# Cross-attention of eight tiles: row-tiled scores, and a context that leaves TensorE transposed

### What does this kernel compute?

```python
q = _ln((x @ Wq).reshape(b, s1, H, HD), qn_w, qn_b)
k = _ln(kv[..., :HD], kn_w, kn_b)              # 112 main keys
k_dca = _ln(kv_dca[:, :, 0], kn_dca_w, kn_dca_b)   # 16 keys
ctx = _attn(qT, k.transpose(0, 2, 1, 3), v.transpose(0, 2, 1, 3))
ctx_dca = _attn(qT, k_dca.transpose(0, 2, 1, 3), v_dca.transpose(0, 2, 1, 3))
x = x + jnp.tanh(g_xattn[0]) * ((ctx + ctx_dca) @ Wo + bo)
...
# _attn: p = softmax(q k^T * SCALE), then p @ v, head by head
# then: layer norm, up/down layers, top-k of product keys, gathered experts
```

### Which lines change?

- Scores: `k2` holds the turned keys twice, once with the even heads kept and once with the odd ones (zeros come from a scale and bias multiplied by a parity). Two heads share 32 rows. A matmul takes 32 rows of the queries and 32 rows of `k2` (256 columns: two heads), and four such row groups write four banks. GpSimd's masking goes.
- Context: a head's values (32 columns: both sides) are the stationary operand and its turned probabilities move. Four heads write four groups of 32 partitions. The context comes out transposed, in four blocks, with the sides on separate rows; its turn goes.
- Sums: a block of ones per side, in the same four column groups, gives every context element its sum in the same place. VectorE inverts all 512 columns and multiplies once.
- The projection has four blocks of rows of `w_o` instead of two, each row of `w_o` twice (once for each side), so it adds the sides. `w_o` arrives by eight transfers instead of one.
- GpSimd copies each tile's values to a fixed place (`v_now`).
- The order of the loop on TensorE, ScalarE and VectorE is new, and the first similarities and their top keys move behind the last attention step.

```diff
-        k_diag = heads_area(0, H).rearrange("p (g h) c -> p g h c", g=G)
+        RG = P // 32
+        k2 = area[:, 0:2 * G * P].rearrange("p (g a c) -> p g a c", g=G, a=2)
+        place = [(r, g, a) for r in range(RG) for g in range(G) for a in range(2)]
+        head_at = [g * HG + 2 * r + a for r, g, a in place]
...
-        v_ext = area[:, o:o + B * H * 2 * (HD + 1)].rearrange("p (b h s d) -> p b h s d", b=B, h=H, s=2)
-        o += B * H * 2 * (HD + 1)
-        ctx_part = area[:, o:o + 2 * D].rearrange("p (h s d) -> p h s d", h=H, s=2)
+        v_all = area[:, o:o + B * D * 2].rearrange("p (b h s d) -> p b h s d", b=B, h=H, s=2)
+        o += B * D * 2
+        rsum = area[:, o:o + 2 * D]
...
+        v_now = area2[:, 1536:2048].rearrange("p (h c) -> p h c", c=2 * HD)
+        side_ones = sb("side_ones", [P, 2, HD])
+        wo_sb = sb("wo_sb", [P, RG, D])
...
-            def diagonals(t):
-
-                pool.wait_ge(s("k_t_ready"), 2 * (t + 1))
-                for g in range(G):
-                    reuse(pool, "scores_ready", G * t + (g + 1 - G))
-                    pool.tensor_tensor(k_diag[:, g, :, :], k_t[:, g, :].unsqueeze(1).broadcast_to([P, HG, P]),
-                                       head_mask[:, :].unsqueeze(2).broadcast_to([P, HG, P]), ALU.mult).then_inc(s("k_diag_ready"), 1)
+            def copy_v(t):
+
+                pool.wait_ge(s("v_ready"), 2 * (t + 1))
+                reuse(pool, "pv_ps", t)
+                pool.tensor_copy(v_now[:, :, :].rearrange("p (b h) c -> p b h c", b=1),
+                                 v_all[:, bass.ds(t, 1), :, :, :].rearrange("p b h s d -> p b h (s d)")).then_inc(s("v_now_ready"), 1)
...
-                if there(t + 1):
-                    diagonals(t + 1)
+                if there(t):
+                    copy_v(t)
...
-                reuse(act, "k_diag_ready", G * t)
-                act.activation(k_t[:, :, 0:MAIN], tk[:, :, 0:MAIN], ACT.Identity, scale=wb[:, 2:3], bias=wb[:, 3:4]).then_inc(s("k_t_ready"), 1)
-                act.activation(k_t[:, :, MAIN:P], tk[:, :, MAIN:P], ACT.Identity, scale=wb[:, 4:5], bias=wb[:, 5:6]).then_inc(s("k_t_ready"), 1)
-                reuse(act, "scores_ready", G * t)
+                if at(t, 0):
+                    act.wait_ge(s("wb_k_ready"), 1)
+                reuse(act, "scores_ready", t)
+                for a in range(2):
+                    act.activation(k2[:, :, a, 0:MAIN], tk[:, :, 0:MAIN], ACT.Identity, scale=wb_k[:, a, 0:1], bias=wb_k[:, a, 1:2]).then_inc(s("k2_ready"), 1)
+                    act.activation(k2[:, :, a, MAIN:P], tk[:, :, MAIN:P], ACT.Identity, scale=wb_k[:, a, 2:3], bias=wb_k[:, a, 3:4]).then_inc(s("k2_ready"), 1)
...
-            def take_ctx(t):
-                act.wait_ge(s("ctx_t_ps"), t + 1)
-                reuse(act, "attn_ps", t)
-                act.activation(ctx_t[:, :, :].rearrange("p g c -> p (g c)"), bank[3][:, 0:D], ACT.Copy).then_inc(s("ctx_t_ready"), 1)
...
             def attention(t):
-                if there(t - 1):
-                    take_ctx(t - 1)
-                if there(t):
-                    exps(t, 1)
+                if there(t):
+                    exps(t, 0)
                 if there(t + 1):
                     take_qk(t + 1)
+                if there(t):
+                    take_prob(t, 0)
+                    exps(t, 1)
                 if there(t + 2):
                     squares(t + 2)
+                if there(t - 2):
+                    take_xn1(t - 2)
+                if there(t):
+                    take_prob(t, 1)
+                if there(t + 2):
+                    take_v(t + 2)
                 if at(t, B - 1):
                     silu_up(0, 0)
                     silu_up(0, 1)
-                if there(t):
-                    take_prob(t, 0)
-                    take_prob(t, 1)
-                if at(t, B - 1):
+                if at(t, B):
                     take_hp(0)
-                if there(t + 2):
-                    take_v(t + 2)
                 if there(t - 1) and not at(t, B):
                     norm_x1(t - 1)
-                if there(t + 1):
-                    exps(t + 1, 0)
-                if there(t - 1) and not at(t, B):
-                    take_xn1(t - 1)
...
+            dve.wait_ge(s("head_mask_ready"), 1)
+            link(dve.tensor_reduce(parity[:, :], head_mask[:, :].rearrange("p (r a) -> p a r", a=2), X, ALU.add))
+            dve.wait_ge(s("wb_in"), 16)
+            dve.tensor_tensor(wb_k[:, :, :], wb[:, 2:6].unsqueeze(1).broadcast_to([P, 2, 4]), parity[:, :].unsqueeze(2).broadcast_to([P, 2, 4]),
+                              ALU.mult).then_inc(s("wb_k_ready"), 1)
+            dve.tensor_copy(side_ones[:, :, :], side_mask[:, :].unsqueeze(2).broadcast_to([P, 2, HD])).then_inc(s("side_ones_ready"), 1)
...
-                dve.wait_ge(s("scores_ready"), G * t + g + 1)
+                dve.wait_ge(s("scores_ready"), t + 1)
...
             def take_context(t):
 
-                pv = [bank[1 + g][:, 0:HG * 2 * (HD + 1)].rearrange("p (h s d) -> p h s d", h=HG, s=2) for g in range(G)]
-                for g in range(G):
-                    dve.wait_ge(s("pv_ps"), G * t + g + 1)
-                    last = dve.reciprocal(rsum[:, g * HG:(g + 1) * HG, :], pv[g][:, :, :, SUM])
-                link(last)
-                for g in range(G):
-                    hs = slice(g * HG, (g + 1) * HG)
-                    reuse(dve, "ctx_ready", t)
-                    last = dve.tensor_tensor(ctx_part[:, hs, :, :], pv[g][:, :, :, 0:HD],
-                                             rsum[:, hs, :].unsqueeze(3).broadcast_to([P, HG, 2, HD]), ALU.mult)
-                last.then_inc(s("pv_read"), 1)
-                dve.wait_ge(s("pv_read"), t + 1)
-                reuse(dve, "ctx_t_ps", t)
-                dve.tensor_tensor(ctx_sb[:, :].rearrange("p (h d) -> p h d", d=HD), ctx_part[:, :, 0, :], ctx_part[:, :, 1, :],
-                                  ALU.add).then_inc(s("ctx_ready"), 1)
+                dve.wait_ge(s("pv_ps"), t + 1)
+                link(dve.reciprocal(rsum, bank[0]))
+                reuse(dve, "attn_ps", t)
+                dve.tensor_tensor(ctx_t[:, :, :].rearrange("p r c -> p (r c)"), bank[2], rsum, ALU.mult).then_inc(s("ctx_t_ready"), 1)
...
             def attention(t):
+                if there(t):
+                    softmax_shift(t, 0)
+                if there(t - 1):
+                    take_context(t - 1)
+                if there(t):
+                    softmax_shift(t, 1)
                 if there(t + 2):
                     bias_qk(t + 2)
                 if there(t - 1):
...
-                if there(t + 1):
-                    softmax_shift(t + 1, 0)
-                if there(t):
-                    take_context(t)
-                if there(t + 1):
-                    softmax_shift(t + 1, 1)
...
-            def first_top_keys():
-                dve.wait_ge(s("ctx_t_ps"), B)
-                top_keys(0)
-
-            steps(dve, attention, 2, chain, behind=1, before={B: first_top_keys})
+            steps(dve, attention, 2, chain, behind=1)
+            top_keys(0)
...
-            def scores(t, g):
+            def scores(t):
                 pe.wait_ge(s("q_t_ready"), t + 1)
+                pe.wait_ge(s("k2_ready"), 4 * (t + 1))
                 if at(t, 0):
                     pe.wait_ge(s("simw_ready"), 4)
-                pe.wait_ge(s("k_diag_ready"), G * t + g + 1)
-                reuse(pe, "prob_t_ready", G * t + (g + 1 - G))
-                for half in range(2):
-                    last = mm(bank[4 + 2 * g + half], q_t[:, g, :],
-                              k_diag[:, g, half * HG // 2:(half + 1) * HG // 2, :].rearrange("p h c -> p (h c)"), start=True, stop=True)
+                reuse(pe, "prob_t_ready", G * t)
+                for g in range(G):
+                    for r in range(RG):
+                        rows = slice(32 * r, 32 * (r + 1))
+                        last = mm(bank[4 + r][:, g * 2 * P:(g + 1) * 2 * P], q_t[rows, g, :], k2[rows, g, :, :].rearrange("p a c -> p (a c)"),
+                                  start=True, stop=True)
                 last.then_inc(s("scores_ready"), 1)
...
             def context(t):
 
-                pe.wait_ge(s("qk_ready"), min(t + 3, B) if isinstance(t, int) else t + 3)
                 pe.wait_ge(s("v_ready"), 2 * min(t + 3, B) if isinstance(t, int) else 2 * (t + 3))
-                for g in range(G):
-                    pe.wait_ge(s("prob_t_ready"), G * t + g + 1)
-                    for h in range(HG):
-                        last = mm(bank[1 + g][:, h * 2 * (HD + 1):(h + 1) * 2 * (HD + 1)], prob_t[:, g * HG + h, :],
-                                  v_ext[:, bass.ds(t, 1), g * HG + h, :, :].rearrange("p b s d -> p (b s d)"), start=True, stop=True)
-                    last.then_inc(s("pv_ps"), 1)
-
-            def turn_ctx(t):
-                pe.wait_ge(s("ctx_ready"), t + 1)
```

(110 more changed lines are left out.)

### Where does the old version spend its time?

The page is one execution under the profiler, slowest core; times in us unless marked ns, Lnnn a source line. Parts: engine busy times, 40 slices in busy tenths (PEclk is TensorE's granted clock), DMA queues, the critical chain, the costliest instruction groups (busy, mean ns, idle before and its releaser), DMA issues.

```text
span 440.2 us, 12418 instructions
## 1 busy us (share of the span) xinstructions
PE 374.6 (85%) x4765; PEld 314.2 (71%) x4780; DVE 351.5 (80%) x1179; ACT 212.8 (48%) x452; POOL 51.4 (12%) x57
## 2 busy tenths in 40 slices
PE   0839898989988997846799999899999999993996
PEld 0625666757766685826789799798898898882985
DVE  3798789779778335688987988989989989988770
ACT  1203452463463471462674764764764746744510
POOL 2453321430430400000000000000000000000000
PEclk9976989998998898886899999999999999998889
DMA  7205306000000000040500500500403205005000
GB/s 230 73 23 163 113 1 209 19 13 5 18 0 1 0 1 1 2 191 4 194 3 2 205 4 1 204 0 21 183 0 115 89 0 199 5 0 205 5 13 13
DMA packets 14659, 27.88 MB, mean 63 GB/s; under 512 B 4770, under 2 KB 12964, under 8 KB 13476
## 3 DMA queue, kind: packets, MB, share of 16 engines
q1 hardware_dynamic: 14628, 27.46, 17.9%
HBM read 26.28 MB, written 1.18 MB: 62 GB/s over the span
## 4 chain that ended last, share of the span: by engine, by line
DVE 39%; PE 35%; issue 14%; ACT 6%; DMA 3%; POOL 1%; DVEq 1%; SPq 1%; ACTq 0%; POOLq 0%
PE wide L1152 9%; PE wide L1133 6%; DVE wt_hi L877 6%; PE wide L961 4%; PE bank L978 3%; DVE qk_bits L674 3%; DVE pick L786 2%; DVE area L842 2%; DVE z_k L853 2%; DVE area L852 2%; DVE side_i L812 2%; PE bank L1133 2%; PE bank L1080 2%; PE bank L1161 2%; PE bank L926 2%
## 5 line engine op out<-in xcount | busy, mean ns | idle before, releaser
L1161 PE MATMUL bank<-up_sb,area 128*128 128x256 f32 x256 | 57.2, 382 | 0.7 <-ACT area L562 0.7
L1161 PEld LDWEIGHTS bank<-up_sb,area 128*128 128x128 f32 x256 | 48.0, 190 | 7.0 <-ACT area L562 0.8
L1152 PEld LDWEIGHTS wide<-wt_hi,area 128*128 128x128 bf16 x1536 | 40.5, 97 | 13.0 <-DVE wt_hi L877 8.0
L1152 PE MATMUL wide<-wt_hi,area 128*128 128x32 bf16 x1536 | 41.4, 178 | 8.4 <-DVE wt_hi L877 8.4
L523 ACT ACTIVATE area<-wide 128x512 bf16<-128x512 f32 x72 | 41.1, 600 | 9.0 <-PE wide L1101 6.9
L842 DVE TENSOR_TENSOR area<-lo_hi_k,iota_row 128x2048 bf16<-128x2048 bf16 x32 | 38.8, 1220 | 1.3 <-issue 1.3
L386 POOL TENSOR_TENSOR area<-area,head_mask 128x1024 f32<-128x1024 f32 x16 | 30.0, 1895 | 78.4 <-ACT area L434 78.4
L961 PE MATMUL wide<-area 128*128 128x512 f32 x64 | 37.9, 727 | 0.8 <-POOL area L386 0.5
L442 ACT ACTIVATE area<-area 128x1024 f32<-128x1024 f32 x16 | 16.9, 1057 | 43.2 <-DVE area L697 43.2
L1133 PE MATMUL wide<-area 128*128 128x32 bf16 x1152 | 31.7, 177 | 5.7 <-DVE area L827 5.5
L1133 PEld LDWEIGHTS wide<-area 128*128 128x128 bf16 x1152 | 30.3, 96 | 6.1 <-DVE area L827 5.8
(11 more groups left out here) (159 smaller groups left out, 736.7 us busy)
## 6 DMA issues: line engine op xcount, KB each, us to landing
area<-lo_scratch SPq DMA_DIRECT2D x8, 2048.0 KB, 7.3
up_sb<-up SPq DMA_DIRECT2D x1, 2048.0 KB, 9.2
x<-x SPq DMA_DIRECT2D x1, 1024.0 KB, 7.0
area<-x_t SPq DMA_DIRECT2D x8, 128.0 KB, 2.0
wup_sb<-w_up_t SPq DMA_DIRECT2D x1, 1024.0 KB, 5.1
down_sb<-down_t SPq DMA_DIRECT2D x1, 1024.0 KB, 5.0
out<-y_out SPq DMA_DIRECT2D x8, 128.0 KB, 6.8
area<-w_kv SPq DMA_DIRECT2D x1, 512.0 KB, 3.9
```

Source lines behind the costliest of these rows:

```text
L1152: last = mm(bank[scatter_bank[q]][:, j * 2 * EC:(j + 1) * 2 * EC], pick_k[:, pair, :], wt_hi[:, part, pair, :], start=part == 0, stop=part ...
L1161: last = mm(bank[2][:, 0:D], wt_e[:, c, :], up_sb[:, c, :], start=c == 0, stop=c == EC - 1)
```

### How long did it take before?

| quantity | value |
|---|---|
| median of 3 runs | 440.18 us (438.44 to 446.07) |
| the profiled execution: its own time, its span | 441.93 us, 440.2 us |
| mean granted TensorE clock | 0.934 |
| busy: PE, weight loads, DVE, ACT, POOL | 374.6, 314.2, 351.5, 212.8, 51.4 us |
| context turned, two successive tiles (chain of waits) | at 106.28 and at 122.52 us |

### Did it help?

The edit cost 1.8% of the run time.

The changed kernel takes 448.39 us (median of 4 runs, 445.89 to 449.59) against 440.61 us (median of 4, 438.44 to 446.07): a ratio of 1.0185, 95% interval 1.0155 to 1.0215. The ratio leaves out the run of 446.07 us of the kernel before, which fell in a slower state, so it is not that of the two medians. The changed kernel is slower by some 8 us.

The account below looks back on a forecast made before the run. TensorE bounded the attention loop, then VectorE would: eight tiles saving 1.1 us each give 9 us, the first scores 2 us more, so 440.2 - 11 is 429, stated as 430 us, range 414 to 445.

Parts of the forecast that it names:

- TensorE is relieved and VectorE becomes the limit: Attention loop: TensorE falls from about 16.0 to 11.5 to 12 us a tile, leaving VectorE as the limit.
- The integer shift was held by GpSimd's masking: VectorE in the attention loop: the shift of 32 elements falls from 1.60 to 0.2 us once masking goes.
- The new product of 512: VectorE in the attention loop: one product costs 0.7 us, replacing old context steps of 1.6 us.
- The reciprocal at 2.7 us: VectorE in the attention loop: inverting 512 elements costs 80 ns over the fixed part plus 5 ns an element.
- A step of 15.1 us, 14.1 of it VectorE's work and 1 of waits: Attention loop: VectorE's 13.7 us a tile becomes 14.1, and about 1 us of waits makes 15.1.
- Eight tiles at the full saving of 1.1 us: Attention loop: each of eight tiles, 16.2 us before, saves 1.1 us, 9 us in all.
- A cheap reciprocal: VectorE in the attention loop: if the reciprocal runs like other operations, at 0.7 us, the kernel takes 414 us.
- TensorE's clock: Attention loop: less busy TensorE granted the lower clock, some 17.5 us a tile, 450 us; chance of slower 0.14.
- The first scores 2 us earlier: Start of the attention: the first scores no longer wait for masks, saving 2 us more.
- The end of the attention taken as even: After the attention loop: the tail's reordering neither gains nor loses time.

### Why was the prediction wrong?

Forecast was a gain of 11 us; the kernel became 8 us slower. The main cause is the reciprocal of 512 elements on VectorE: at 3.35 us in every tile it took back nearly all that the relief of TensorE gave. With a copy in its place, which leaves out the division, the kernel took 426.0 instead of 448.39 us. The loss itself came from the start, where TensorE's new program order delays the first scores by 5 us: with the first turn of queries and keys put behind the second tile's projection, and nothing else changed, the kernel took 441.42 us, level with the kernel before (ratio 0.9991). With both edits it took 422.64.

- **TensorE is relieved and VectorE becomes the limit: right.** Scores take 1.15 us a tile where eight 512-column passes took some 3.9, context and sums 1.1 each. The forecast was 1.1, 1 and 1. The Trainium skill (TensorE: Matmul & The Clock Gate, "Measured speedup vs the span model") gives a speedup of 3.07 for four row groups of 512 columns. Here, with 256 columns, 3.9 over 1.15 is 3.4, somewhat more.
- **The integer shift was held by GpSimd's masking: right.** It was forecast to fall from 1.60 to 0.2 us when the masking goes, and took 0.17. The new product of 512 took 0.69 us, forecast 0.7.
- **The reciprocal at 2.7 us: too small.** It took 3.35. The price came from one short instruction (16 elements, 225 ns) after a fixed part of 145 ns borrowed from a subtraction, so 5 ns an element. From 225 ns at 16 to 3348 ns at 512 the slope is 6.30 ns ((3348 - 225) / 496) and the fixed part 124 ns. The Trainium skill (VectorE: DVE Perf Modes, "First, the fixed hardware budget") calls the reciprocal an iterative divide with a repeat count of 8. If that meant eight cycles an element, they would be an estimated 8.3 ns at that page's 0.96 GHz; the measured 6.30 ns decides.
- **A step of 15.1 us, 14.1 of it VectorE's work and 1 of waits: too short, and its sum came out by luck.** Over four steps in the middle of the loop, before and after (busy us and instructions of PE, weight loads, DVE, ACT, POOL; then the granted clock):

```profile
69.64:134.50 64.86, 59.02 (x331) 43.78 (x331) 53.53 (x134) 30.88 (x52) 18.41 (x16) 0.97 0.11 33
73.68:138.12 64.44, 50.81 (x400) 36.13 (x396) 56.93 (x121) 32.13 (x56) 5.77 (x12) 0.89 0.11 32
```

VectorE works 14.2 us a step, as forecast. But the reciprocal is 0.65 above its price, and the 13.7 us a step that the sum began with are 13.4 (53.53 over four): they came from a window of 20 us that holds no whole number of steps. The rest of the sum was off by smaller amounts. Ordinary steps take 15.6 to 15.9 us, with 1.4 to 1.6 in which VectorE does not work.
- **Eight tiles at the full saving of 1.1 us: wrong, and the largest part of the miss.** The step of 16.2 us was read from the middle of the loop and multiplied by eight. The kernel before has seven distances between the first maxima of two tiles' scores: 13.7, 15.6, 16.1, 16.3, 16.3, 16.3, 12.7 us. After they are 12.0, 16.2, 15.7, 17.3, 15.9, 15.6, 13.8. Of the four in the middle three saved 0.4 to 0.6 us each and one lost 1.0; the outer three saved in sum nothing. So the loop gave 0.4 us in all, not 9. A cheap reciprocal alone would not have mended this: for one of 0.7 us the prediction had 414 us, and with the copy, at 0.68 us and steps of 12.8, the kernel took 426.0.
- **TensorE's clock was named only as an unlikely way to lose.** One step took 17.3 us instead of 15.7, also where only the first turn had been moved. TensorE had waited 1.9 us for VectorE's reciprocal and product; the granted clock was 0.76 from 90 to 100 us and 0.73 to 110, so part of both at the lower of its two levels (1.2 of 2.4 GHz), and the projection took twice its time. The chain of waits of the changed kernel, for this step and the next (L709 is the reciprocal, L711 the product, L986 the projection):

```profile
92.07 3.27 DVE area L709
95.45 0.70 DVE area L711
96.28 3.77 PE bank L986 x8
...
109.60 3.37 DVE area L709
113.08 0.70 DVE area L711
113.91 2.00 PE bank L986 x8
```

- **The first scores 2 us earlier: wrong in sign.** They came 5.1 us later. The forecast looked at the masking that goes, and not at where the new order puts the first turn of queries and keys on TensorE: it waits until 31.5 us for the first tile's norm, and the second tile's projection waits behind it until 36.2 us, where the kernel before had it at 22.5. With that one turn moved the first maximum came at 39.6 us, 0.8 us ahead of the kernel before. So without that delay the term was worth 0.8, not 2. In all three kernels the first maximum stands directly behind the second tile's norm on VectorE (whose last product starts at 39.8 us before, 44.9 after and 39.0 with the turn moved); the first scores were ready at 37.2 with the turn moved and waited for it. The masks were not what held it.
- **The end of the attention taken as even: wrong by 2.0 us.** From the last tile's first maximum to the first top keys it is 25.9 us against 23.9 before, and the chain of waits goes through two reciprocals there (from 154.5 and from 167.2 us). With the copy this stretch fell to 22.5 us.

Summed on the profiles, start, loop, end and expert layer (not touched) are 5.1 - 0.4 + 2.0 + 0.6, the 7.2 us between the spans of 440.2 and 447.4 but for rounding. Against the forecast the loop missed by 8.6 us, the start by 7.1, the end by 2.0. What was only read from the traces, and not run by itself, is the lower clock's share: no run held the clock and kept the reciprocal.

### What carries over to other kernels?

When a matmul's layout saves work on TensorE by spreading a small quantity over many columns, price the elementwise work that then runs on all of them: here 16 reciprocals an instruction became 512, and a slope taken from a short instruction was 20% too low. (No run here inverted the sums before they were spread.) Multiply a step's saving by the steps that really have that length, and read the first steps of a reordered software pipeline by themselves: an instruction that must wait, placed early in an engine's program, holds up everything behind it.

### What did the runs show of the hardware that was not expected?

A VectorE reciprocal costs 6.3 ns an element (3.35 us for 512), six times the subtraction's 1.06 ns; a copy of the same 512 elements from PSUM took 0.68 us. TensorE was granted less clock in the loop when VectorE bounded it: 0.89 over four steps (0.76 and 0.73 between 90 and 110 us), against 0.97 before, although it worked less, 12.7 us a step against 14.8. With the copy the clock was 1.00 from 60 to 120 us, and TensorE's longest wait in that stretch 1.2 us instead of 1.9; that the shorter waits kept the clock up is not shown.

An instruction of VectorE on 32 integers took 1.60 us beside GpSimd's masking and 0.17 without it. In the first tile the same instruction still took 5.41 us in both kernels, beside a GpSimd fill of 5.22 us that ended with it. So GpSimd work can lengthen even VectorE's smallest instructions, also at the start, where the first tile's norm is what the first turn waits for.
